# Weighting of the values in the second edge stage: from GpSimd to VectorE, as the first operation of a step

## The chip, the cores and the metric

The kernel runs on one core of a Trainium2 chip. The metric is device time in microseconds (us) for one launch, the median of several runs. Five engines work side by side, each through its own queue in order: TensorE (PE in the profile; its weight loads are PEld), VectorE (DVE), ScalarE (ACT), GpSimd (POOL) and SyncE (SP, which here only issues DMAs). Semaphores alone order one engine against another.

## The reference, cut to what matters

Two message-passing layers on a graph of 12500 nodes and 200000 edges, each followed by a layer norm. The change lies in the edge part of the second layer, which is an attention over the edges that share a destination node:

```python
a = jnp.einsum('ehk,hk->eh', _smooth_leaky(alpha), alpha_dot)      # one logit per edge and head
a = jnp.exp(a - amax[edge_dst])
a = a / (jax.ops.segment_sum(a, edge_dst, num_segments=n)[edge_dst] + 1e-12)
ns = jax.ops.segment_sum(vs * a[..., None], edge_dst, num_segments=n).reshape(n, H * H0)
nv = jax.ops.segment_sum(vv * a[..., None, None], edge_dst, num_segments=n).reshape(n, H * H1, 3)
```

There are 8 heads, and each edge has 20 values per head (8 scalars and 12 vector components). The product `vs * a`, `vv * a` is the operation that is moved.

## The kernel before, in words

The work comes in stages, one after another: the first edge stage (`layer0_edges`), a node update, the second edge stage (`layer1_edges`), and a last node update. The second edge stage is the one that changes. It walks over 392 blocks of 4 x 128 edges; a block is a step. Eight steps are a pass, and there are 49 passes: the first and the last are written out, the others are a loop. `At(t, r)` is step r of pass t. Four steps are a group: the maximum over a segment is found for a whole group at a time, so every fourth step has extra work.

Each engine has its own program, with the steps in the same order but with different leads. In the body of step i:

- SyncE loads window rows, indices and coefficients for later steps and stores finished sums.
- GpSimd starts four indirect DMAs (L1932) that add gathered rows onto `m_` (in the profile e_m) for its step. After them `weighted(i, 8)` (L1916) multiplies, in place, the 20 values of each of 32 segments of `val` (e_val), 8 steps back, by the first element of the segment, which by then holds the exponential of the logit. It waits for `exped`, which ScalarE raises when it has taken that exponential for a group (L2232), and raises `u_ready`.
- VectorE does in this order: `sums` of the step ahead (L1960 to L1968, from e_m), on every fourth step `scans` (L2031 to L2046, which makes e_top, the maxima), `selections` (L1950), `results` of the step behind (L2008 to L2024, the last of which writes the logit), on every fourth step `shift` (L2053, maximum subtracted from the logit), `weigh` of the step ahead (L1980 to L1986, which makes e_d for TensorE), and `members` (L1998, which compares two rows of destinations and makes e_q, a 0/1 matrix, for the block 5 steps back).
- TensorE spreads the windows, turns blocks (transposes) and maps them; `totals` (L2143) multiplies e_q with the weighted e_val for the block 6 steps back, and waits for both `u_ready` and `q_ready`. The step with r = 0 or 4 ends with `logits_up` (L2176), which waits for the logit; the one with r = 1 or 5 has `tops_down` (L2181), which waits for e_top. Its first matmuls after the transposes back are `weights` (L2104), once per step.
- ScalarE moves results out of PSUM (L2255 and others).

The tiles that the moved operation and `members` touch are all in SBUF; `sums` also reads two operands from SBUF, whereas `weigh` and most of `results` read one from PSUM (named ps).

Of the kernel before, what the change touches and what calls it, by code (L numbers as in the profile page):

```python
# [77 lines left out]
class Mem:  # L78
# [12 lines left out]
    def sb(self, name, shape, dt=F32):  # L91
        return self.ctx.enter_context(self.nc.sbuf_tensor(name, shape, dt))

    def sem(self, name):
        self.sems.append(self.nc.alloc_semaphore(name))
        return self.sems[-1]
# [10 lines left out]
def bc(ap, count, at):  # L107

    shape = list(ap.shape)
    return ap.unsqueeze(at).broadcast_to(shape[:at] + [count] + shape[at:])  # L110

def gate(eng, k):

    eng.wait_ge(k["ready"], 4)
# [168 lines left out]
STEPS = 8  # L285
PASSES = SB // STEPS
# [27 lines left out]
def passes(eng, body):  # L314
    body(0)
    with eng.Fori(1, PASSES - 1) as t:
        body(t)
    body(PASSES - 1)
# [1417 lines left out]
SEG = 21  # L1736
# [4 lines left out]
def layer1_edges(nc, m, k, ps, W, TS, TD, index, LR, BASE, iota, dstI, rows_dst, heads_dst, H, yx, TOT):  # L1741

    own = ExitStack()
    with own:
# [16 lines left out]
        val = sb("e1_val", [R, 2, 16, ROW])  # L1761
# [15 lines left out]
        exped, mkept, u_ready, summed, totkept = (sem("e1_" + n) for n in (  # L1777
            "exped", "mkept", "u_ready", "summed", "totkept"))
# [8 lines left out]
        def values(i):  # L1787
            return val[:, i.r // 4, 4 * (i.r % 4):4 * (i.r % 4) + 4].rearrange("r c (h x) -> r c h x", x=SEG)
# [11 lines left out]
        with nc.Block() as block:  # L1800
# [105 lines left out]

            @block.gpsimd
            def _(pool):
                def weighted(i, back):

                    j = i.r - back
                    slot, gp = j % STEPS, j % STEPS // 4
                    gate(pool, k)
                    pool.wait_ge(exped, i.uses(2, j // 4 + 1))
                    u = val[:, gp, 4 * (slot % 4):4 * (slot % 4) + 4].rearrange("r c (h x) -> r (c h) x", x=SEG)
                    pool.tensor_tensor(u[:, :, 1:SEG], u[:, :, 1:SEG], bc(u[:, :, 0], SEG - 1, 2), ALU.mult  # L1916
                                       ).then_inc(u_ready, 1)

                def body(t):
                    for r in range(STEPS):  # L1920
                        i, gp = At(t, r), r // 4
                        if r % 4 == 0:
                            gate(pool, k)
                            pool.wait_ge(at_here[gp], i.uses(16, 16))
                        for c in range(GT):
                            if c % 2 == 0:
                                gate(pool, k)
                                pool.wait_ge(far_kept, i.n(2, c // 2 + 1))
                                pool.sem_inc(begun, 1)
                                gate(pool, k)  # L1930
                            col = 4 * (r % 4) + c
                            pool.indirect_dma_start(m_[:, r % 4, c, :], None, TS, bass.IndirectOffsetOnAxis(  # L1932
                                ap=at[:, gp, col:col + 1], axis=0), compute_op=ALU.add).then_inc(rows_here[r % 4], 16)
                        if not i.before(8):
                            weighted(i, 8)
                passes(pool, body)
                for r in range(8):
                    weighted(At(PASSES, r), 8)

            @block.vector  # L1940
            def _(dve):
# [11 lines left out]
                def sums(i):  # L1953

                    s = i.r % 4
                    gate(dve, k)
                    dve.wait_ge(rows_here[s], i.uses(128, 64 * (i.r // 4) + 64))
                    vec = m_[:, s, :, S:X].rearrange("n c (i u) -> n c i u", i=3)
                    y = [bc(yx[:, j:j + 3, bass.ds(i.n(4), GT)].rearrange("n i c -> n c i"), V, 3) for j in range(3)]
                    dve.tensor_tensor(prod[:], vec, y[0], ALU.mult)  # L1960
                    dve.tensor_tensor(cA[:, :, 0:2], vec[:, :, 1:3], y[2][:, :, 0:2], ALU.mult)
                    dve.tensor_tensor(cA[:, :, 2], vec[:, :, 0], y[2][:, :, 2], ALU.mult)
                    dve.tensor_tensor(cB[:, :, 0], vec[:, :, 2], y[1][:, :, 0], ALU.mult)
                    dve.tensor_tensor(cB[:, :, 1:3], vec[:, :, 0:2], y[1][:, :, 1:3], ALU.mult).then_inc(crossed, 1)
                    gate(dve, k)
                    dve.wait_ge(crossed, i.n(1, 1))
                    dve.tensor_reduce(dot[:], prod[:].rearrange("n c i u -> n c u i"), AX.X, ALU.add)
                    dve.tensor_tensor(cr[:], cA[:], cB[:], ALU.subtract).then_inc(mixed, 1)  # L1968
# [19 lines left out]
                def members(i):  # L1988

                    j = i.r - 5  # L1990
                    slot, gp = j % STEPS, j % STEPS // 4
                    cols = slice(4 * (slot % 4), 4 * (slot % 4) + 4)
                    gate(dve, k)
                    dve.wait_ge(row_here[gp], i.uses(16, 16 * (j // STEPS) + 16))
                    if not i.before(7):
                        gate(dve, k)
                        dve.wait_ge(summed, i.n(2, 2, 7))
                    dve.tensor_tensor(q[:, j % 2], row[:, gp, R * cols.start:R * cols.stop].rearrange(  # L1998
                        "r (c e) -> r c e", c=GT), bc(dstI[:, 0, bass.ds(i.n(4, 0, 5), GT)], R, 2), ALU.is_equal
                                      ).then_inc(q_ready, 1)  # L2000

                def results(i):
# [20 lines left out]
                    dve.wait_ge(silued, i.n(2, 2))  # L2023
                    dve.tensor_reduce(values(i)[:, :, :, 0], s3, AX.X, ALU.add).then_inc(logit, 1)  # L2024

                def scans(i):

                    gp = 1 - i.r // 4
                    gate(dve, k)
                    dve.wait_ge(dh_here[gp], i.uses(16, 16 * (i.r // 4)))  # L2030
                    dve.tensor_tensor(mask[:, 1:R], dh[:, gp, 1:R], dh[:, gp, 0:R - 1], ALU.not_equal).then_inc(apart, 1)  # L2031
                    gate(dve, k)
                    dve.wait_ge(apart, i.groups(0))
                    dve.tensor_scalar(mask[:, 1:R], mask[:, 1:R], -BIG, None, ALU.mult).then_inc(masked, 1)
                    gate(dve, k)
                    dve.wait_ge(masked, i.groups(0))
                    gate(dve, k)
                    dve.wait_ge(xT, i.groups(0))
                    dve.tensor_tensor_scan(fwd[:], mask[:, 0:R], ps[:, 7, 0:R], -BIG, ALU.add, ALU.max
                                           ).then_inc(forward, 1)  # L2040
                    gate(dve, k)
                    dve.wait_ge(forward, i.groups(0))
                    if not i.before(8):
                        gate(dve, k)
                        dve.wait_ge(mT, i.groups(-1))
                    dve.tensor_tensor_scan(top[:, ::-1], mask[:, R:0:-1], fwd[:, ::-1], -BIG, ALU.add, ALU.max  # L2046
                                           ).then_inc(scanned, 1)

                def shift(i):
                    gate(dve, k)  # L2050
                    dve.wait_ge(mT, i.groups(0))
                    to = logits(1 - i.r // 4)
                    dve.tensor_tensor(to, to, ps[0:R, 7, 128:256], ALU.subtract).then_inc(shifted, 1)  # L2053

                def body(t):
                    for r in range(STEPS):
                        i, after = At(t, r), At(t, r + 1) if r + 1 < STEPS else At(t + 1, 0)
                        more = not (isinstance(t, int) and t == PASSES - 1 and r == STEPS - 1)
                        if more:
                            sums(after)  # L2060
                        if r % 4 == 1 and not i.before(5):
                            scans(i)
                        if i.plus(4).within():
                            selections(i.plus(4))
                        if not i.before(1):
                            results(i.plus(-1))
                        if r % 4 == 1 and not i.before(5):
                            shift(i)
                        if more:
                            weigh(after)  # L2070
                        if not i.before(5):
                            members(i)
# [14 lines left out]
                scans(At(PASSES, 0))  # L2087
                shift(At(PASSES, 0))
                for r in range(5):
                    members(At(PASSES, r))  # L2090

            @block.tensor
            def _(pe):
# [1039 lines left out]
```

## Time and profile before

| | us |
|---|---|
| median of three timed runs | 10097.84 |
| lowest and highest of them | 10063.66, 10109.07 |
| profiled execution, its own time | 10064.59 |
| its span, first to last instruction | 10062.5 |

| engine | busy us | share of the span |
|---|---|---|
| TensorE (matmul) | 8731.8 | 87% |
| VectorE | 7958.4 | 79% |
| GpSimd | 7733.9 | 77% |
| ScalarE | 4874.1 | 48% |

The second edge stage reaches from about 5650 to about 9336 us. The table's shares are means over stages with different limits, so what the change is worth has to be read from that stage alone. A busy time ends at an instruction's recorded end; on VectorE the next instruction often starts some hundredths of a microsecond before that.

### The profile page before, as it was taken

Reading aid. Unit: us, or ns where it says so; the run is one execution under the profiler, and the core shown is the slowest. Engines: PE = TensorE matmul, PEld = TensorE weight load, DVE = VectorE, ACT = ScalarE, POOL = GpSimd, SP = SyncE. Lnnn points to the kernel's source line nnn. Section 1 sums busy time; section 2 is a strip of 40 time slices with the busy share of each in tenths; the row PEclk is TensorE's granted clock in tenths of the full one; section 3 lists DMA queues with packets and bytes.
Section 4 is the critical chain, followed back from the end, with each engine's and each line's share of the span. In section 5 each row is a group of like instructions: output and inputs, shape, how many; then the busy total and the mean of one; then the engine's idle time right before and its main releaser. Section 6 shows DMA issues by size and latency. Waiting matters only on the chain. (4 is left out here: it accounts for less than half of the span.)

```text
span 10062.5 us, 191932 instructions
## 1 busy us (share of the span) xinstructions
PE 8731.8 (87%) x34728; PEld 5186.5 (52%) x34728; DVE 7958.4 (79%) x15008; ACT 4874.1 (48%) x9073; POOL 7733.9 (77%) x4771
## 2 busy tenths in 40 slices
PE   0788888888888889999999699999999999999588
PEld 0444444444444423222222477777777777777233
DVE  3177777777777668888888699999999999999455
ACT  0176666666666611111111355555555555555255
POOL 4378888888888878888888588888888888887331
PEclk5599999999999989999999799999999999999699
DMA  5588888888888799999999366666666666665222
GB/s 205 177 161 173 165 165 167 164 170 166 165 165 169 142 225 228 223 231 228 228 232 224 85 144 143 140 142 146 144 141 141 144 145 144 141 142 133 59 69 54
DMA packets 1232080, 1618.01 MB, mean 161 GB/s; under 512 B 218498, under 2 KB 1007501, under 8 KB 1175885
## 3 DMA queue, kind: packets, MB, share of 16 engines
q1 hardware_dynamic: 755862, 1273.87, 46.2%
q0 software_dynamic: 475584, 338.58, 26.5%
q14 instruction: 590, 4.83, 0.1%
q8 instruction: 44, 0.72, 0.0%
HBM read 1533.80 MB, written 444.07 MB: 197 GB/s over the span
## 5 line engine op out<-in xcount | busy, mean ns | idle before, releaser
L1932 POOL DMA_INDIRECT e_m<-TS,e_at x1568 | 2582.3, 1647 | 529.2 <-issue 462.4
L442 POOL DMA_INDIRECT sums<-e_total,e_place x1568 | 2505.7, 1598 | 573.6 <-DMA sums<-e_total,e_place 314.2
L579 PE MATMUL ps<-e_win,e_pick 128*128 128x448 f32 x3136 | 1335.9, 571 | 155.5 <-DVE e_u L476 106.5
L579 PEld LDWEIGHTS ps<-e_win,e_pick 128*128 128x128 f32 x3136 | 620.9, 203 | 919.6 <-issue 835.2
L2255 ACT ACTIVATE e_dT<-ps 128x512 f32<-128x512 f32 x1176 | 660.1, 596 | 485.6 <-PE ps L2129 353.2
L1094 POOL TENSOR_TENSOR n_zv<-n_zv,n_ast 128x1536 f32<-128x1536 f32 x200 | 752.1, 3761 | 160.3 <-DMA n_zv<-in_x_groups 148.3
L2255 ACT ACTIVATE e_oT<-ps 128x512 f32<-128x512 f32 x784 | 468.6, 598 | 645.6 <-PE ps L2157 283.8
L1299 PE MATMUL ps<-n_z,w_uss 128*64 128x512 f32 x1600 | 745.8, 610 | 23.8 <-DVE n_z L1142 22.9
L742 DVE SCALAR_TENSOR_TENSOR r_y<-ps,w_rb,r_rstd 128x512 f32<-128x512 f32 x394 | 295.4, 750 | 583.6 <-issue 537.9
L1916 POOL TENSOR_TENSOR e_val<-e_val 128x640 f32<-128x640 f32 x392 | 667.0, 1702 | 101.1 <-ACT e_val L2232 101.1
L1098 POOL TENSOR_TENSOR n_zv<-n_zv 128x512 f32<-128x512 f32 x400 | 689.4, 1723 | 36.8 <-POOL n_zv L1094 0.4
L711 PE MATMUL ps<-r_sq,w_avg 128*128 128x512 f32 x788 | 467.5, 678 | 277.0 <-issue 277.0
L1998 DVE TENSOR_TENSOR e_q<-e_row,dstI 128x512 f32<-128x512 int32 x392 | 684.6, 1747 | 13.3 <-PE ps L2143 13.3
L2104 PE MATMUL ps<-w_r,e_h 128*128 128x224 f32 x3136 | 661.6, 354 | 0.7 <-DVE e_d L1986 0.7
L2129 PE MATMUL ps<-ident,e_d 128*128 128x128 f32 x4704 | 641.9, 273 | 3.5 <-ACT e_dT L2255 2.0
L2118 PE MATMUL ps<-e_win,e_pick 128*128 128x160 f32 x3136 | 573.4, 306 | 76.8 <-DMA e_win<-TD 66.3
L592 PEld LDWEIGHTS ps<-e_u,e_q 128*128 128x128 f32 x3136 | 539.4, 191 | 187.6 <-issue 187.6
L620 ACT ACTIVATE e_far<-ps,attr 128x160 f32<-128x160 f32 x1176 | 445.4, 391 | 350.8 <-PE ps L579 235.7
L2118 PEld LDWEIGHTS ps<-e_win,e_pick 128*128 128x128 f32 x3136 | 476.0, 192 | 244.2 <-issue 237.7
L2143 PEld LDWEIGHTS ps<-e_val,e_q 128*128 128x128 f32 x3136 | 496.8, 193 | 198.0 <-issue 153.4
L2143 PE MATMUL ps<-e_val,e_q 128*128 128x168 f32 x3136 | 586.1, 310 | 8.0 <-ACT e_tot L2266 7.5
L592 PE MATMUL ps<-e_u,e_q 128*128 128x194 f32 x3136 | 583.7, 329 | 0.0
(437 smaller groups left out, 19530.3 us busy)
## 6 DMA issues: line engine op xcount, KB each, us to landing
e_win<-T SPq DMA_DIRECT2D x1568, 168.0 KB
n_z<-in_x_groups SPq DMA_DIRECT2D x400, 512.0 KB
n_zv<-in_x_groups SPq DMA_DIRECT2D x800, 192.0 KB
TOT<-e_tot SPq DMA_DIRECT2D x392, 352.0 KB
e_row<-in_src_rows SPq DMA_DIRECT2D x98, 1024.0 KB
e_local<-LR SPq DMA_DIRECT2D x196, 512.0 KB
e_row<-in_dst_rows SPq DMA_DIRECT2D x98, 1024.0 KB
e_win<-TD SPq DMA_DIRECT2D x1568, 60.0 KB
```

The source lines that it names most:

```text
L442: pool.indirect_dma_start(sums[c], bass.IndirectOffsetOnAxis(ap=place[:, r % 4, c:c + 1], axis=0), total[:, r % 4, c, 0:MSG0], None, compu ...
L579: pe.matmul(g[:, c, :], pick[:, p, R * c:R * c + R], win[:, s, c, :], start=True, stop=True).then_inc(spread, 1)
L592: last = pe.matmul(out[:, c, :], q[:, p, c, :], u[:, p, c, :], start=True, stop=True)
L1094: pool.tensor_tensor(zv[:, b], zv[:, b], ast[:, g.p], ALU.mult).then_inc(zv_ready, 1)
L1098: pool.tensor_tensor(zv[:, b, 0], zv[:, b, 0], zv[:, b, i], ALU.add).then_inc(zv_ready, 1)
L1299: last = pe.matmul(ps[0:S, U0, :], W["uss"][:, 4 * s + j, :], z[:, s % 4, j, :], start=False, stop=False)
L1916: pool.tensor_tensor(u[:, :, 1:SEG], u[:, :, 1:SEG], bc(u[:, :, 0], SEG - 1, 2), ALU.mult).then_inc(u_ready, 1)
L1932: pool.indirect_dma_start(m_[:, r % 4, c, :], None, TS, bass.IndirectOffsetOnAxis(ap=at[:, gp, col:col + 1], axis=0), compute_op=ALU.add). ...
L1998: dve.tensor_tensor(q[:, j % 2], row[:, gp, R * cols.start:R * cols.stop].rearrange("r (c e) -> r c e", c=GT), bc(dstI[:, 0, bass.ds(i.n(4 ...
L2118: last = pe.matmul(to[:, c % 2], pick[:, p, R * c:R * c + R], win[:, s, c, :], start=True, stop=True)
L2143: last = pe.matmul(tot2[:, c % 2], q[:, j % 2, c, :], val[:, slot // 4, 4 * (slot % 4) + c, :], start=True, stop=True)
L2255: act.activation(to, ps[:, bank(i, 2 + j), :], ACT.Copy).then_inc(kept, 1)
```

## The change

The function `weighted` leaves GpSimd's program and enters VectorE's. The arithmetic, the shapes, the wait for `exped` and the signal `u_ready` stay. It now stands first in VectorE's body of a step, ahead of `sums`, and it treats the block 6 steps back, as `totals` of the same step on TensorE does. After the loop VectorE's last six are interleaved with `members`, where GpSimd had eight at the end.

```diff
             @block.gpsimd
             def _(pool):
-                def weighted(i, back):
-
-                    j = i.r - back
-                    slot, gp = j % STEPS, j % STEPS // 4
-                    gate(pool, k)
-                    pool.wait_ge(exped, i.uses(2, j // 4 + 1))
-                    u = val[:, gp, 4 * (slot % 4):4 * (slot % 4) + 4].rearrange("r c (h x) -> r (c h) x", x=SEG)
-                    pool.tensor_tensor(u[:, :, 1:SEG], u[:, :, 1:SEG], bc(u[:, :, 0], SEG - 1, 2), ALU.mult
-                                       ).then_inc(u_ready, 1)
-
                 def body(t):
...
-                        if not i.before(8):
-                            weighted(i, 8)
                 passes(pool, body)
-                for r in range(8):
-                    weighted(At(PASSES, r), 8)
...
+                def weighted(i):
+
+                    j = i.r - 6
+                    slot, gp = j % STEPS, j % STEPS // 4
+                    gate(dve, k)
+                    dve.wait_ge(exped, i.uses(2, j // 4 + 1))
+                    u = val[:, gp, 4 * (slot % 4):4 * (slot % 4) + 4].rearrange("r c (h x) -> r (c h) x", x=SEG)
+                    dve.tensor_tensor(u[:, :, 1:SEG], u[:, :, 1:SEG], bc(u[:, :, 0], SEG - 1, 2), ALU.mult
+                                      ).then_inc(u_ready, 1)
+
...
+                        if not i.before(6):
+                            weighted(i)
                         if more:
                             sums(after)
...
                 for r in range(5):
+                    weighted(At(PASSES, r))
                     members(At(PASSES, r))
+                weighted(At(PASSES, 5))
```

GpSimd's queue inside the loop, about one and a half steps of it, before (L1932 starts an indirect DMA, L1916 is the weighting, L1928 reads a register for a wait):

```order
L1932 DMA e_m<-TS,e_at 128x160 x2
L1916 TENSOR_TENSOR e_val<-e_val 128x32x20
L1928 REGISTER_ALU
L1932 DMA e_m<-TS,e_at 128x160 x2
L1928 REGISTER_ALU
L1932 DMA e_m<-TS,e_at 128x160 x2
L1916 TENSOR_TENSOR e_val<-e_val 128x32x20
```

The same place of the changed kernel, where L1922 and L1918 are the lines that were L1932 and L1928:

```order
L1918 REGISTER_ALU
L1922 DMA e_m<-TS,e_at 128x160 x2
L1918 REGISTER_ALU
L1922 DMA e_m<-TS,e_at 128x160 x2
L1918 REGISTER_ALU
```

Nothing but indirect DMAs is left on GpSimd in this stage.

VectorE's queue where one step of the loop ends and the next begins, before: the end of `weigh` (e_d), `members` (e_q), and the start of `sums` of the next step (e_prod, e_cA):

```order
L1986 TENSOR_TENSOR e_d<-ps,e_dot 128x4x32
L1997 REGISTER_ALU
L1998 ISA
L1998 TENSOR_TENSOR e_q<-e_row,dstI 128x512
L1960 ISA
L1960 TENSOR_TENSOR e_prod<-e_m,yx 128x384
L1961 ISA
L1961 TENSOR_TENSOR e_cA<-e_m,yx 128x4x64
```

The same place of the changed kernel, whose lines L1972, L1984, L1946 and L1947 are the ones that were L1986, L1998, L1960 and L1961:

```order
L1972 TENSOR_TENSOR e_d<-ps,e_dot 128x4x32
L1983 REGISTER_ALU
L1984 ISA
L1984 TENSOR_TENSOR e_q<-e_row,dstI 128x512
L2019 TENSOR_TENSOR e_val<-e_val 128x32x20
L1946 ISA
L1946 TENSOR_TENSOR e_prod<-e_m,yx 128x384
L1947 ISA
L1947 TENSOR_TENSOR e_cA<-e_m,yx 128x4x64
```

One instruction (L2019) has come in between `members` of a step and `sums` of the next; all else on VectorE keeps its order. The queues of TensorE and ScalarE are the same in both.

## Rows read from the trace of the kernel before

**Rows 1.** Windows, one of the steady second edge stage: busy time (count) by engine.

```profile
core 0: us, PE busy (x) PEld busy (x) DVE busy (x) ACT busy (x) POOL busy (x), PEclk, DMA share, GB/s
...
7000.00:8000.00 1000.00, 945.05 (x5451) 766.19 (x5450) 971.97 (x2296) 578.95 (x1242) 851.78 (x541) 1.00 0.65 143
```

**Rows 2.** Waits from 7000 to 8000 us: total us, times, longest.

```profile
PE ps L2181 <- DVE e_top L2046: 37.2, 27, 1.5
...
PE ps L2176 <- issue: 15.3, 18, 1.2
...
DVE e_prod L1960 <- issue: 6.1, 14, 0.6
```

**Rows 3.** Groups by line from 7000 to 8000 us.

```profile
L1932 POOL DMA_INDIRECT e_m<-TS,e_at x433 | 715.2, 1652 | 128.6 <-issue 127.2 <-ACT e_m L2246 1.4
L1998 DVE TENSOR_TENSOR e_q<-e_row,dstI 128x512 f32<-128x512 int32 x108 | 191.9, 1777 | 0.0
...
L1960 DVE TENSOR_TENSOR e_prod<-e_m,yx 128x384 f32<-128x384 f32 x109 | 59.7, 548 | 6.1 <-issue 6.1
```

**Rows 4.** TensorE's part of the timeline: start us, length us, instructions.

```profile
7489.75 1.68 PE L2104 MATMUL ps<-w_r,e_h 128*128 128x224 f32 x8
...
7498.61 1.68 PE L2104 MATMUL ps<-w_r,e_h 128*128 128x224 f32 x8
...
7503.68 0.33 PE L2181 MATMUL ps<-ident,e_top 128*128 128x128 f32 x1 [1.51 <-DVE e_top L2046]
...
7508.98 1.68 PE L2104 MATMUL ps<-w_r,e_h 128*128 128x224 f32 x8
...
7517.48 1.68 PE L2104 MATMUL ps<-w_r,e_h 128*128 128x224 f32 x8
```

**Rows 5.** Timeline of the same steps, VectorE, GpSimd and ScalarE around the moved operation.

```profile
7499.42 0.55 DVE L1960 TENSOR_TENSOR e_prod<-e_m,yx 128x384 f32<-128x384 f32 x1
...
7506.62 0.48 ACT L2232 ACTIVATE e_val<-e_val 128x128 f32<-128x128 f32 x1 [0.63 <-DVE e_val L2053]
...
7508.23 0.76 DVE L1998 TENSOR_TENSOR e_q<-e_row,dstI 128x512 f32<-128x512 int32 x1
...
7508.91 0.55 DVE L1960 TENSOR_TENSOR e_prod<-e_m,yx 128x384 f32<-128x384 f32 x1
...
7511.20 1.87 POOL L1932 DMA_INDIRECT e_m<-TS,e_at  x1 [0.31 <-issue]
...
7511.36 0.74 PE L2143 MATMUL ps<-e_val,e_q 128*128 128x168 f32 x4
...
7515.91 2.96 DVE L1998 TENSOR_TENSOR e_q<-e_row,dstI 128x512 f32<-128x512 int32 x1
...
7516.47 1.85 POOL L1916 TENSOR_TENSOR e_val<-e_val 128x640 f32<-128x640 f32 x1
...
7518.80 0.55 DVE L1960 TENSOR_TENSOR e_prod<-e_m,yx 128x384 f32<-128x384 f32 x1
```

**Rows 6.** Instructions on tile e_q in both edge stages: ns min/median/max, first and last start.

```profile
L505 DVE TENSOR_TENSOR e_q<-e_row,e_at x392: 671/684/720, 477.0 to 3486.9; 128x512 f32<-128x512 int32 x196
L1998 DVE TENSOR_TENSOR e_q<-e_row,dstI x392: 679/1939/3000, 5727.5 to 9327.0; 128x512 f32<-128x512 int32 x196
```

**Rows 7.** Page, costliest groups: GpSimd's indirect DMAs in the first edge stage, e_q and weighting in the second.

```profile
L442 POOL DMA_INDIRECT sums<-e_total,e_place x1568 | 2505.7, 1598 | 573.6 <-DMA sums<-e_total,e_place 314.2
...
L1998 DVE TENSOR_TENSOR e_q<-e_row,dstI 128x512 f32<-128x512 int32 x392 | 684.6, 1747 | 13.3 <-PE ps L2143 13.3
...
L1916 POOL TENSOR_TENSOR e_val<-e_val 128x640 f32<-128x640 f32 x392 | 667.0, 1702 | 101.1 <-ACT e_val L2232 101.1
```

**Rows 8.** Groups by line, VectorE, 2900 to 3200 us (first edge stage).

```profile
L476 DVE TENSOR_TENSOR e_u<-e_far,ps 128x640 f32<-128x640 f32 x39 | 31.7, 812 | 0.0
```

**Rows 9.** Timeline of 9286 to 9289 us, weightings in a row on GpSimd.

```profile
9286.93 3.04 POOL L1916 TENSOR_TENSOR e_val<-e_val 128x640 f32<-128x640 f32 x2 [9.55 <-ACT e_val L2232]
...
9287.25 1.61 DVE L1960 TENSOR_TENSOR e_prod<-e_m,yx 128x384 f32<-128x384 f32 x1
```

## The prediction

> **What bounds the kernel now.** The change touches the second edge stage alone, so I read that stage and not the page's means. First the windows [rows 1]: in a steady stretch of 1000 us VectorE is busy 972 us, TensorE 945, GpSimd 852, ScalarE 579, with TensorE at the full clock (1.00). Two engines are nearly full, so the next question is who waits for whom. In the waits of that stretch [rows 2] the reader is to look for VectorE: it waits for no other engine. What stands against it is 6.1 us before `sums`, put down to "issue". TensorE does wait: 37.2 us at `tops_down` for e_top and 15.3 us at `logits_up`, which depends on the logit; both are made by VectorE. So VectorE sets the pace and TensorE's slack shows once per group of four steps.
>
> The timeline of TensorE puts sizes on this [rows 4]. From one `weights` (L2104) to the next is a step: 7508.98 to 7517.48 is 8.50 us, with TensorE going straight through. The step before took 10.37 us, of which 1.51 was the wait for e_top, so 8.86 without it; the one before that, with `logits_up` and no wait, took 8.86. TensorE alone would need 8.50 + 8.50 + 8.86 + 8.86 = 34.7 us for four steps. The stretch has 108 instructions of L1998, one per step [rows 3], so a step takes 9.26 us and four take 37.0. TensorE could go 2.3 us faster per group; VectorE could not.
>
> Where does VectorE's time go? The odd one among its instructions is `members` (L1998). It is 128x512 and takes 1777 ns on average here [rows 3], but anything from 679 to 3000 over the stage [rows 6]. The same comparison in the first edge stage (L505) took 671 to 720 ns in all 392 cases [rows 6]. The difference is what GpSimd does. In the first stage it runs 1568 indirect DMAs and no weighting [rows 7]; in the second it also runs L1916, both of whose operands are in SBUF like those of `members`. The timeline shows them meeting [rows 5]: `members` starts at 7515.91, the weighting at 7516.47, which ends at 18.32, and `members` ends at 18.87, 0.55 us after it. At 7508.23 `members` met only the tail of a weighting and took 0.76. Where `sums` meets two weightings in a row, at the stage's end, L1960 takes 1.61 us [rows 9] instead of 0.548 [rows 3]. And L1960 in steady state keeps its 548 ns although GpSimd is nearly always in an indirect DMA. So a weighting on GpSimd holds up a VectorE instruction that reads two SBUF operands, and an indirect DMA does not.
>
> **The change, part by part.**
>
> *What goes from VectorE's way.* With no weighting on GpSimd, all 392 `members` should cost what L505 costs. Their total is 684.6 us [rows 7]; 392 x 0.684 [rows 6] is 268.1. Gain 416.5 us, all on the engine that sets the pace. Bounds: nothing, if the hold-up were due to the DMAs too, and 684.6 − 392 x 0.671 = 421.6 with the fastest L505. I take 416: 392 undisturbed cases say so.
>
> *What comes onto VectorE.* 392 instructions, 128x640, both operands in SBUF. The nearest row is L476, 128x640, at 812 ns [rows 8], with one operand in PSUM; that this matters little is seen at 128x512 and below, where operand places differ and times do not. Consecutive instructions overlap: `members` at 7508.23 took 0.76 and the next began at 7508.91, 0.68 later; the one of 2.96 us gave way after 2.89 [rows 5]. So a weighting occupies 0.812 − 0.075 = 0.74 us. Bounds: 0.60 (that of `members`, 0.684 − 0.08, which has fewer elements) and 0.82 (no overlap). Six of the 392 lie after the loop, where VectorE does not set the pace; 386 x 0.74 = 286 us.
>
> *What goes from GpSimd.* 667.0 us of weighting [rows 7]. GpSimd waited on nothing for long, but it does not set the pace afterwards either: four DMAs of 1652 ns and 0.30 us between them [rows 3] are 7.8 us a step, and at the slow ones' 1.87 + 0.31 [rows 5] 8.7 us. Worth nothing by itself.
>
> *The ends.* The held-up `sums` at the end (L1960 to L1963, about 1.06 us each) go, 4 us. The first `totals` after the loop then waits for a weighting that stands behind `shift`, about 1.4 us. Net 3 us gained.
>
> *New waits.* `weighted` waits for `exped`, and all of VectorE's step is queued behind it. The tight case is the step after `shift`: there ScalarE's exponential (L2232) ended at 7507.10, and VectorE, done with `members`, would begin the weighting at 7508.23 + 0.60 = 7508.83 [rows 5]. Margin 1.7 us, so I cost it at nothing; the cover is `weigh` and `members`, which stand between. In the other direction `totals` waits for `u_ready`. It began at 7511.36 in the step where VectorE's body began at 7508.91 [rows 5]; a weighting put there ends at 7509.72, 1.6 us early. In the next step VectorE's body began at 7518.80, late only because `members` had been held 2.2 us, which goes.
>
> *Where the stall goes.* For four steps VectorE gains 4 x (1.747 − 0.684 − 0.74) = 1.3 us. Bodies can be checked from start to start: L1960 at 7508.91 to `members` at 7515.91 is 7.00 us, and with scans 7499.42 to 7508.23, 8.81 [rows 5]. So four bodies are 3 x 7.00 + 8.81 + 4 x (0.60 + 0.74) = 35.2, and by difference 37.0 − 1.3 = 35.7. Both are above TensorE's 34.7. VectorE stays the bound, TensorE's wait per group shrinks from 2.3 to about 1 us, and nothing else has to give.
>
> *Two rules of the Trainium skill weighed.* By Perfetto Trace Analysis, Optimizing Scalar/DVE Operations, a saturated VectorE is to be relieved by giving work to other engines, which speaks against putting work on one that is 97% busy; by that alone the sum would be +286 us. The same section warns that GpSimd and VectorE share an SBUF read port. SBUF — State Buffer, Who interferes with whom, makes that an exclusive hold between a VectorE instruction with two SBUF inputs and a GpSimd instruction that reads SBUF, given to whichever issues first. The trace agrees that it is a hold for the whole instruction (0.55 us after the end), but differs on the order: `members` started 0.56 us ahead of the weighting and still lost.
>
> **The sum.** −416 + 286 − 3 = −133 us. The profiled execution's own time is 10064.6, giving 9932; that execution lies 33 us under the median of the runs shown, 10097.8, from which the same sum gives 9965. Between the two I forecast 9948 us.
>
> **Rivals.**
>
> 1. *The hold stays (slower).* GpSimd's indirect DMAs, not its weighting, would hold `members` and the weighting. For it: the 2.96 us case began while a DMA was still under way. Against: L505 and L1960. Price: all 286 us with no gain, about 10370. It decides once `members` and the weighting together stay more than 0.33 us a step above 0.60 + 0.74. Chance 0.06. The rule on a saturated VectorE would give the same time.
> 2. *A new wait takes part.* If ScalarE's exponential came later than now by more than the 1.7 us of margin, VectorE would stand in one step of four; each microsecond costs 98 us. At 0.7 us beyond the margin half of the gain is gone: about 10015. For it: ScalarE's queue holds results of `totals` ahead of the exponential. Against: it is busy only 58% [rows 1]. Chance 0.12, a third of it within half a per cent of no change.
> 3. *VectorE gains more, TensorE becomes the bound.* If the weighting cost less than 0.74 and waits went, four steps would come down to TensorE's 34.7: 98 x 2.3 = 225 us, 9860 or so. Chance 0.06.
> 4. *No change.* VectorE's hold-up might only have filled time in which it would have waited for something else, so that this wait appears instead, near 10080. For it: GpSimd too is without long waits now. Against: TensorE waits for VectorE, not the reverse. Chance 0.04.
>
> **How the numbers follow.** The forecast has 0.72, with 9890 to 9990 as its own range (the bounds 0.60 and 0.82 move the sum by +31 and −54 us, and single runs lie 45 us apart). The range 9880 to 10030 takes in most of rival 2 and part of 3. About 0.5%, 50 us, is what a measurement of this kernel can tell from no change. Faster: 0.72 + 0.08 + 0.06 = 0.86; within: 0.04 + 0.04 = 0.08; slower: 0.06.
>
> **What would show each step.** `members` at 0.68 with a narrow spread; the weighting at 0.81 on VectorE; VectorE still with no wait for another engine and still near 97% busy; a step of about 8.9 us in place of 9.26; the wait for e_top at some 1 us per group, that at `logits_up` gone; GpSimd idle between DMAs. Wrong if `members` keeps a spread to 2 us or more, if `weighted` shows waits for L2232, or if `sums` and the weighting stretch when DMAs run.

## The result, and the profile after

| | kernel before | changed kernel |
|---|---|---|
| median of five runs each, us | 10097.84 | 10010.49 |
| lowest and highest | 10063.66, 10109.07 | 9998.41, 10053.88 |
| profiled execution, span | 10062.5 | 10051.9 |
| `members` of the second edge stage, first to last start | 3599.5 | 3538.7 |

The ratio is 0.9924, interval 0.9898 to 0.9949: faster by 87 us, where 133 to 150 were forecast. The two spans differ by less than the medians because the profiled execution of the changed kernel was the slowest of its five and came 35 us later to the second edge stage, whose first `members` started at 5727.5 us before [rows 6] and at 5762.2 now. That part of the program is unchanged, and runs of one kernel lie 45 us apart. So I compare the stage itself: from the first `members` to the last it shrank by 3599.5 − 3538.7 = 60.8 us. A second profile of the same changed kernel (the first experiment) gives 3528.3, that is 71 us.

The tile e_q, the counterpart of [rows 6]: in the second edge stage `members` (now L1984) costs the same as in the first, with hardly any spread.

```profile
L505 DVE TENSOR_TENSOR e_q<-e_row,e_at x392: 671/684/728, 478.3 to 3485.6; 128x512 f32<-128x512 int32 x196
L1984 DVE TENSOR_TENSOR e_q<-e_row,dstI x392: 679/681/693, 5762.2 to 9300.9; 128x512 f32<-128x512 int32 x196
```

The window of [rows 1] again, then the groups by line of VectorE in it (L2019 is the weighting, L1984 `members`, L1946 the start of `sums`).

```profile
core 0: us, PE busy (x) PEld busy (x) DVE busy (x) ACT busy (x) POOL busy (x), PEclk, DMA share, GB/s
7000.00:8000.00 1000.00, 958.99 (x5546) 783.42 (x5545) 949.35 (x2441) 588.75 (x1264) 717.72 (x439) 0.99 0.66 146
```

```profile
L2019 DVE TENSOR_TENSOR e_val<-e_val 128x640 f32<-128x640 f32 x110 | 90.2, 820 | 21.4 <-issue 21.4
L1984 DVE TENSOR_TENSOR e_q<-e_row,dstI 128x512 f32<-128x512 int32 x110 | 74.9, 681 | 0.0
...
L1946 DVE TENSOR_TENSOR e_prod<-e_m,yx 128x384 f32<-128x384 f32 x110 | 60.7, 552 | 0.0
```

There are 110 steps in 1000 us, so four take 36.4 us, against 37.0 before and 35.7 forecast. VectorE's busy time went down, from 972 to 949, although it was to stay near 97%: it now stands still for some other reason. The waits of the same window (total us, times, longest), the counterpart of [rows 2], name it.

```profile
DVE e_val L2019 <- issue: 21.4, 14, 1.8
PE ps L2181 <- DVE e_top L2042: 20.8, 24, 1.2
...
PE ps L2176 <- issue: 18.1, 14, 1.6
...
DVE e_cB L1949 <- issue: 7.5, 14, 0.7
```

VectorE still waits for no other engine. But 14 times each it waits up to 1.8 us ahead of the weighting and 0.7 ahead of L1949, for nothing that the profile shows. Fourteen in 110 steps is once in a pass of eight.

**Where in the pass.** VectorE's timeline of the changed kernel at such a place (start us, length us, instruction, idle time before it), and then of the kernel before at its own:

```profile
7090.72 0.68 DVE L1984 TENSOR_TENSOR e_q<-e_row,dstI 128x512 f32<-128x512 int32 x1
7093.16 0.82 DVE L2019 TENSOR_TENSOR e_val<-e_val 128x640 f32<-128x640 f32 x1 [1.76 <-issue]
...
7094.70 0.28 DVE L1948 TENSOR_TENSOR e_cA<-e_m,yx 128x128 f32<-128x128 f32 x1
7095.62 0.29 DVE L1949 TENSOR_TENSOR e_cB<-e_m,yx 128x128 f32<-128x128 f32 x1 [0.63 <-issue]
```

```profile
7080.52 1.94 DVE L1998 TENSOR_TENSOR e_q<-e_row,dstI 128x512 f32<-128x512 int32 x1
7082.81 0.56 DVE L1960 TENSOR_TENSOR e_prod<-e_m,yx 128x384 f32<-128x384 f32 x1 [0.35 <-issue]
```

The place is the back edge of the pass loop: `members` is the last operation of a pass, and the weighting now the first of the next. The trace also records the sequencer's instructions. There VectorE's loop branch starts at 7089.45 and the next instruction of its program at 7092.98, 3.5 us later; over the 47 branches of the stage the mean is 3.3 us in both kernels. SyncE's mean is 3.0 to 3.2, ScalarE's 0.22, TensorE's 0.26, and GpSimd's 0.17 over the 46 branches that are taken. In the kernel before, the operations already in VectorE's queue lasted nearly as long as that, since the last of them was a `members` held up for 1.94 us; only 0.35 us showed. Now `members` ends after 0.68, and 1.76 us show. Another 0.63 show a few operations later, where VectorE's sequencer stands a second time: one of its instructions starts at 7093.71 and the next at 7095.69. Over the stage (waits from 5700 to 9340 us, changed kernel, then before):

```profile
DVE e_val L2019 <- issue: 72.6, 46, 1.8
DVE e_cB L1949 <- issue: 26.3, 46, 0.7
```

```profile
DVE e_prod L1960 <- issue: 21.5, 46, 0.7
```

That is 72.6 + 26.3 − 21.5 = 77.4 us more. The forecast sum of −133 with this on top gives −56; the stage shows −61. That the two come so close is in part luck, as the account of the sum below shows.

### The profile page after: what moved, and what is told of

It reads as the page before. It is cut to its first block and busy times, and to the rows that moved or that the text cites. A ratio compares the mean times of both kernels' runs of the same rounds, so it can differ in the third digit from the quotient of the medians.

```text
span 10051.9 us, 191932 instructions
## 1 busy us (share of the span) xinstructions
PE 8761.3 (87%) x34728; PEld 5212.3 (52%) x34728; DVE 7833.3 (78%) x15400; ACT 4877.9 (49%) x9073; POOL 7199.4 (72%) x4379
## 5 line engine op out<-in xcount | busy, mean ns | idle before, releaser
L1922 POOL DMA_INDIRECT e_m<-TS,e_at x1568 | 2561.3, 1633 | 1057.9 <-ACT e_m L2246 676.0
L1299 PE MATMUL ps<-n_z,w_uss 128*64 128x512 f32 x1600 | 754.5, 616 | 26.3 <-DVE n_z L1142 25.3
L2104 PE MATMUL ps<-w_r,e_h 128*128 128x224 f32 x3136 | 666.9, 356 | 2.9 <-issue 1.8
L2129 PEld LDWEIGHTS ps<-ident,e_d 128*128 128x128 f32 x4704 | 562.2, 141 | 23.5 <-issue 3.8
L2104 PEld LDWEIGHTS ps<-w_r,e_h 128*128 128x128 f32 x3136 | 570.6, 193 | 6.7 <-issue 5.3
```

Source lines behind the costliest of these rows:

```text
L1299: last = pe.matmul(ps[0:S, U0, :], W["uss"][:, 4 * s + j, :], z[:, s % 4, j, :], start=False, stop=False)
L2104: last = pe.matmul(w4[:, c, 0:224], hh[:, p, R * c:R * c + R], W["r3"][:], start=True, stop=True)
L2129: last = pe.transpose(ps[:, bank(i, 2 + j), R * c:R * c + R], d[:, p, c, j, :], I[0:R, 0:R])
```

## The experiments

The theory: GpSimd's multiplication did hold `members`, and its going gives what was forecast; but the length of the held-up `members` had covered VectorE's loop branch, which now shows. The main rivals: the issue waits are something else than the branch; or VectorE's gap only stands beside another wait at the same place. The first four kernels ran on one chip (kernel before there: 10056.91 us), the next four on another (10072.68), the last on a third (10062.01).

| kernel | median us | ratio to before | `members`, first to last, us |
|---|---|---|---|
| changed, again | 9975.97 | 0.9921 [0.9902, 0.9939] | 3528.3 |
| changed, hint on VectorE's loop | 9953.63 | 0.9892 [0.9872, 0.9913] | 3504.7 |
| before, hint on VectorE's loop | 10049.67 | 0.9991 [0.9978, 1.0005] | 3596.6 |
| changed, idle multiplication on GpSimd | 10409.06 (one run) | | 3947.5 |
| changed, hints on VectorE's and SyncE's loops | 9896.20 | 0.9822 [0.9796, 0.9849] | 3422.1 |
| before, the same two hints | 10069.54 | 0.9994 [0.9980, 1.0009] | 3583.0 |
| changed, hint on SyncE's loop alone | 10008.55 | 0.9931 [0.9910, 0.9952] | 3535.7 |
| changed, two hints, no weighting | 9841.62 | 0.9780 [0.9752, 0.9808] | 3381.3 |
| changed, hint on SyncE, VectorE's pass written out | 9898.67 | 0.9839 [0.9826, 0.9853] | 3425.3 |

**The changed kernel again**, without an edit, as the base on that chip.

> The changed kernel as it is, on the chip of the next runs, so that they can be compared with it. Both theories: about 0.992 of the kernel before, and VectorE idle for nothing but issue, 1.5 us ahead of the weighting and 0.5 us ahead of L1949 once per pass of the loop.

0.9921: the result repeats, and so do VectorE's waits (63.7 us ahead of the weighting and 22.9 ahead of L1949, 46 times each).

```diff
+def hinted_passes(eng, body):
+    body(0)
+    with eng.bass.Fori(1, PASSES - 1, engines=OrderedEngineSet([eng.engine]), hint_back_edge=True) as t:
+        body(t)
+    body(PASSES - 1)
...
-                passes(dve, body)
+                hinted_passes(dve, body)
```

> The changed kernel with a prefetch hint on the branch that closes VectorE's loop over passes, nothing else. Theory A (members no longer covers the 3.3 us that VectorE's sequencer takes from this branch to the next instruction): the two gaps after the branch, 98.9 us in the stage, nearly vanish, VectorE's step comes to about 8.9 us, and the time falls by 60 to 95 us under e1. Theory B (the missing part of the gain went into TensorE's drops to the lower clock and its waits, and the gaps on VectorE only fill time that would be waited anyway): under 20 us.

The step from the branch to the next instruction of the body fell to 0.32 us, and both waits of VectorE are gone. But the time fell by 22 us only, not the 60 to 95 of theory A and nearer to the less than 20 of theory B. VectorE now waits elsewhere, 13.8 us in the window ahead of `results` (L2002). Of TensorE's waits between 7000 and 8000 us in this kernel, those that are new:

```profile
PE ps L2112 <- issue: 19.8, 19, 2.3
...
PE ps L2126 <- DMA e_win<-TD: 11.2, 11, 1.3
...
PE ps L2112 <- DMA e_h<-H: 2.4, 7, 0.6
```

L2112 is `weights` (L2104 in the changed kernel) and L2126 spreads the windows; both want tiles that SyncE loads. SyncE's queue at a pass boundary:

```profile
7267.50 0.43 SPq L1861 DMA_DIRECT2D TOT<-e_tot  x1
7273.11 0.36 SPq L1838 DMA_DIRECT2D e_win<-TD  x1
...
7278.32 0.45 SPq L1861 DMA_DIRECT2D TOT<-e_tot  x1
7280.53 0.32 SPq L1838 DMA_DIRECT2D e_win<-TD  x1
```

From the last DMA of a pass to the first of the next are 5.6 us, within a pass 2.2. SyncE has the same branch latency, 3.5 us on average in this run, and once VectorE no longer lags by as much, the late loads are what TensorE waits for. That became the next theory, with the rival that the transfers themselves were late.

**The kernel before with the same hint.**

> The kernel before with the same hint. Theory A: only 21.5 us lay open behind the branch, because the held-up members covered the rest, so the time falls by 5 to 22 us, which may not be told from no change. If the branch cost both kernels the same, it falls by as much as e2 does under e1.

No change that can be told, although the step from the branch fell to 0.3 us there too and the 21.5 us of issue before `sums` went: the rest of the branch had been covered. The hint does nothing for a kernel that does not wait for its branch, and so its gain in the changed kernel is no general speed-up.

**A multiplication on GpSimd that nobody needs**, of the same shape, on tiles of its own, after its four DMAs.

```diff
+                        pool.tensor_tensor(spill[:, :, 1:SEG], idle[:, :, 1:SEG], bc(idle[:, :, 0], SEG - 1, 2), ALU.mult
+                                           ).then_inc(idled, 1)
```

> The changed kernel, with GpSimd doing after its four DMAs a multiplication of the same size and shape as the old weighting, on tiles of its own that nobody else uses. If the hold of two-operand instructions by GpSimd's multiplication is what members lost, members goes back to a median near 1.9 us and a spread to 3, a step gains about 1 us, and the time is near 10430. If members was shortened by something else in the change, it keeps 0.68 us and the time stays near 10010.

Near the expected time, but not the expected `members`: their median is 1.28 us and not 1.9, with a longest of 2.98. Groups by line, 7000 to 8000 us, then the timeline of one step:

```profile
L1993 DVE TENSOR_TENSOR e_q<-e_row,dstI 128x512 f32<-128x512 int32 x98 | 121.0, 1235 | 0.0
L2016 DVE TENSOR_TENSOR e_silu<-e_silu,w_ad 128x256 f32<-128x256 f32 x98 | 103.1, 1053 | 0.0
```

```profile
7300.24 1.85 POOL L1931 TENSOR_TENSOR e_spill<-e_idle 128x640 f32<-128x640 f32 x1
...
7301.36 1.29 DVE L1993 TENSOR_TENSOR e_q<-e_row,dstI 128x512 f32<-128x512 int32 x1
...
7309.22 2.38 DVE L2016 TENSOR_TENSOR e_silu<-e_silu,w_ad 128x256 f32<-128x256 f32 x1
7309.45 1.86 POOL L1931 TENSOR_TENSOR e_spill<-e_idle 128x640 f32<-128x640 f32 x1
```

`members` is slow again though no data ties it to that multiplication, and the hold falls on another VectorE operation with two SBUF inputs as well: L2016, which is L2007 of the changed kernel and takes 0.414 us on average there, takes 2.38 here. It ends 0.29 us after GpSimd's although, by the recorded starts, it had begun 0.23 earlier. In the window `members` loses 121.0 − 98 x 0.681 = 54 us and L2016 103.1 − 98 x 0.414 = 63, together 1.19 us a step; in the kernel before `members` lost 1.777 − 0.684 = 1.09.

**Hints on VectorE's and SyncE's loops.**

```diff
-                passes(sp, body)
+                hinted_passes(sp, body)
```

> The changed kernel with the prefetch hint on the pass loops of both VectorE and SyncE. Theory (what the branch of VectorE cost was uncovered by the change, and with that mended the branch of SyncE shows next, because the loads of e_h and e_win come late once a pass): SyncE's 3.5 us from its branch to its next instruction go to about 0.3, TensorE's waits at weights (L2112) and spreads (L2126) fall to nearly nothing, and the time falls another 30 to 50 us below that of the hint on VectorE alone, to a ratio of 0.984 to 0.987 to the kernel before, which is about the 133 us that the prediction's sum gave. Rival (those loads are late for another reason, the transfers themselves or the order of the queue): under 10 us from the hint on VectorE alone, ratio about 0.988 to 0.989, waits at L2126 for e_win as before.

176 us under the kernel before, and 0.9822 against 0.9892 with one hint: somewhat more than expected, and a version that beats both kernels. The waits of TensorE's matmuls at L2112 fall to 0.5 us in the window, that for e_win is gone, and VectorE waits for nothing. Its timeline over four steps, from `members` (L1992) and weighting (L2027) to the fourth `members` after them:

```profile
7303.85 0.69 DVE L1992 TENSOR_TENSOR e_q<-e_row,dstI 128x512 f32<-128x512 int32 x1
7304.45 0.83 DVE L2027 TENSOR_TENSOR e_val<-e_val 128x640 f32<-128x640 f32 x1
7305.18 0.56 DVE L1954 TENSOR_TENSOR e_prod<-e_m,yx 128x384 f32<-128x384 f32 x1
...
7339.02 0.68 DVE L1992 TENSOR_TENSOR e_q<-e_row,dstI 128x512 f32<-128x512 int32 x1
```

`members` occupies 7304.45 − 7303.85 = 0.60 us, the weighting 0.73, and four steps 35.17.

**The kernel before with both hints.**

> The kernel before with the same two hints. Theory: VectorE held up by members is still the bound and had its branches covered, so the time stays within 20 us of the kernel before (ratio 0.997 to 1.000); then this run against the changed kernel with two hints gives the worth of the change with the branches out of the way, about 1.3 per cent. Rival (the branches cost both kernels alike): this kernel gains as much from the hints as the changed one, 50 us or more.

No change again. So with no branch in the way the moved weighting is worth 10069.54 − 9896.20 = 173 us in the medians, 1.7% where about 1.3 was expected, and 3583.0 − 3422.1 = 161 in the stretch of `members`.

**The hint on SyncE alone**, the last edit without that of VectorE.

> The changed kernel with the hint on SyncE's pass loop alone. Theory: VectorE's own branch still leaves it without work for 2.1 us per pass, ahead of the weighting and of sums, and sets the time: within 15 us of the changed kernel (ratio 0.991 to 0.993). Rival (SyncE's late loads were the cause of all the waits at the pass boundary, and VectorE's gap only stood beside them): it gains 50 us or more, as with both hints.

No gain that can be told from the changed kernel, with VectorE's waits still there (67.5 and 25.9 us, 46 times each). The two latencies run side by side: with either one left, most of the time is lost.

**Both hints, no weighting.**

```diff
-                    dve.tensor_tensor(u[:, :, 1:SEG], u[:, :, 1:SEG], bc(u[:, :, 0], SEG - 1, 2), ALU.mult
-                                      ).then_inc(u_ready, 1)
+                    dve.sem_inc(u_ready, 1)
```

> The changed kernel with two hints and the weighting's multiplication left out of the second edge stage (its counter is raised without it, so the values stay unweighted). Shows what the weighting costs on VectorE when no branch stands in the way. If VectorE still sets the pace with both hints, the time falls until TensorE's own 34.7 us per four steps bound it: from about 35.7 by 1.0 us, 98 groups, some 90 to 100 us lower, with TensorE's waits near nothing and VectorE busy under 90 per cent. If TensorE or the loads already bound it, the fall is under 30 us.

55 us under the kernel with both hints, between the two figures of the expectation. That figure had been worked out with 35.7 us per four steps; with the measured 35.17 and TensorE's 34.7 it is 98 x 0.47 = 46. The window from 7000 to 8000 us shows TensorE full, and VectorE at 92%, a little above what was expected:

```profile
7000.00:8000.00 1000.00, 993.95 (x5832) 818.41 (x5831) 919.38 (x2453) 618.80 (x1326) 739.59 (x462) 1.00 0.69 152
```

**VectorE's pass written out 23 times**, without a hint on it, with that on SyncE kept. This is to tell the branch from the fetching of instructions as such.

```diff
+    with eng.Fori(0, 2) as q:
+        for d in range(23):
+            body(q * 23 + (1 + d))
```

> The changed kernel with the hint on SyncE's pass loop, and VectorE's pass written out 23 times in its loop without a hint, so that VectorE branches twice in the stage instead of 46 times but still brings in every instruction of every pass. Theory (the gap is the branch: the wait for the first instructions at its target): the issue waits ahead of the weighting and of the first part of sums fall from 46 times to about two, and the time is that of the changed kernel with both hints, ratio 0.980 to 0.985 to the kernel before, although the packets of the instruction queue come back to about 360 from 130. Rival (what costs is the bringing in of instructions as such, branch or not): the gaps stay in total near 90 us, spread over the pass, and the ratio stays near 0.993, that of the hint on SyncE alone.

The time is that of both hints, and VectorE's two waits shrink to one each in 1000 us (1.2 and 0.7 us). So the gap is the branch, and the hint is only one cure. The packets of the instruction queue came back, to 255 and not to the 360 expected. The page's row for that queue in the changed kernel, with both hints, and with the pass written out:

```profile
q14 instruction: 590, 4.83, 0.2%
```

```profile
q14 instruction: 130, 1.06, 0.0%
```

```profile
q14 instruction: 255, 2.09, 0.1%
```

With one hint, on either engine, it is 360. So each of the two loops brought in 230 packets, five in each of its 46 rounds. In the two runs with one hint the trace shows when, for the loop without it: in every round the first of the five starts between the branch and the next instruction, the second within 4.7 us of the branch, the others later in the round. With both hints nothing moves on that queue from 6000 to 9000 us. Written out, VectorE's instructions come by 125 packets, and VectorE hardly waits for them.

## Why the prediction was partly right

Direction and mechanism were right, and the time came out 87 us lower where 133 to 150 were forecast. It lies outside the forecast's own range, 9890 to 9990, and inside the wider one, 9880 to 10030, which was to take in most of rival 2 and part of rival 3. Neither happened, so that the wider range held is in part luck.

**What goes from VectorE's way: right.** `members` at 0.681 for 0.684 forecast, with a spread of 14 ns, 267 us in all for 268. That it was GpSimd's multiplication, not its DMAs, is shown by the idle multiplication, which brings the hold back. Rival 1 is out.

**What comes onto VectorE: right.** 0.819 us for 0.812, and 0.73 of occupied time for 0.74.

**The new waits: right as far as they went.** No wait for the exponential shows in the changed kernel, so rival 2 did not happen; the margin held.

**Where the stall goes: this step failed**, at "nothing else has to give". The prediction read the 6.1 us of issue before `sums` [rows 2] as all that stood against VectorE and did not ask what ended it, or what lay over it. It recurs once a pass, and behind it lay a branch latency of 3.3 us, nearly hidden under the very hold-up that the change removes. The missing term is +77 us in the sum. With it −133 becomes −56; the two profiles of the stage show −61 and −71, and the medians −87, whose interval is −51 to −103. The wait at `logits_up`, which was to go, stayed at 18.1 us for the same reason: 14 times, once per pass. It is 18.2 with the hint on SyncE alone, and no such wait shows in that window in the two runs of the changed kernel with the hint on VectorE's loop. That at `tops_down` did shrink as said, from 37.2 to 20.8 us.

**The sum itself was low.** The prediction had two figures for four steps, 35.2 us from the bodies and 35.7 by difference, and took the second. With both hints four steps take 35.17: the bodies were right. The difference of 0.5 us is 49 us over 98 groups, and without the branches the change gains 161 to 173 us, not 133. So two errors partly cancel: a gain that was understated by 28 to 40 us, and a cover that was not priced. The second is more than VectorE's 77 us of waits: in the stretch of `members` the change is worth 161 us with the hints and 61 and 71 without, so the branches took 90 to 100. Where the difference of 0.5 us per four steps comes from can be read from the means. The sum set the mean of all 392 `members`, 1747 ns, against the 37.0 us of a stretch where it is 1777 [rows 3]: 0.12 us. The issue ahead of `sums`, 6.1 us in 27 groups, goes with the branch: 0.23. And `selections`, in which the prediction looked for no gain, takes 476 ns with both hints and 503 before in that stretch: 0.11. Together that is 0.46 of the 0.5. (In the working of the range the two shifts stand in the wrong order: the bound 0.60 moves the sum by −54 us and 0.82 by +31.)

**TensorE as the bound** (rival 3) is close but not reached: with two hints VectorE has 35.17 us and TensorE 34.7, and only without the weighting does TensorE fill the stretch.

## What to carry to other kernels

Before an operation is made shorter, look at what it lies over: a wait that recurs once per loop pass, however small, may be the uncovered end of a much longer latency on the same engine. Then count issue waits against the loop's period, and look for the same latency on the other engines, because when one stops hiding it the next one shows. A mended wait is worth its length only if nothing stands beside it: here the mends gave 22 us or nothing apart, and about 100 together (0.9921 against 0.9822, on two chips; 106 and 117 us in the stretch of `members`, from the two profiles of the changed kernel).

## What the runs showed of the hardware

Without a hint a loop's back edge cost 3.3 us on VectorE (339 to 355 recorded instructions per pass) and 3.0 to 3.2 on SyncE (341) in the two kernels, but 0.2 to 0.3 on ScalarE (276), TensorE (1004, its weight loads among them) and GpSimd (69 to 85). So the length of the loop alone does not decide. The Trainium skill, Runtime: NRT & Kernel Launch, Instruction fetch mechanics, says that a taken branch to a target outside the instructions at hand must wait for a fetch. The trace agrees for VectorE and SyncE, by the packet that starts in every such wait and by the kernel written out; why the other loops escape no run here shows. By the same section of the Trainium skill kernels prefer to be written out where they can. The last experiment agrees, at 0.9839 of the kernel before, and a hint did as well, at 0.9822. What the hint does inside the chip no run shows.

TensorE's granted clock dropped too. In the changed kernel it fell to a half, 1.2 of 2.4 GHz, right after a wait of 1.49 us at `logits_up` that ended at 7173.28. TensorE was busy all through the stretch at half clock (windows):

```profile
7174.40:7177.70 3.30, 3.30 (x15) 3.20 (x14) 3.29 (x9) 0.91 (x3) 1.58 (x1) 0.50 0.33 99
7177.80:7200.00 22.20, 22.20 (x133) 18.46 (x132) 21.54 (x58) 14.52 (x32) 16.09 (x11) 1.00 0.75 170
```

Between 5800 and 9200 us this happens 12 times, and in the kernel before not at all, though TensorE waits as long there at another place [rows 4]. The 12 stretches are 41 us in all, so they took at most 20 us of work from TensorE, which needs 34.7 of the 36.4 us per four steps; the second profile of the same kernel has five. What tells the two kernels apart, and what it cost in time, no run here shows by itself.
